# Expert products of a convolution with mixture of experts: plain fp32 in quarters of the array instead of split fp32r over all of it

### Which function is being tuned?

```python
def _L0_conv_ref(x, weight, bias):
    dqx, dqw = _fake_quant(x, weight)
    out = lax.conv_general_dilated(dqx, dqw, (1, 1), ((1, 1), (1, 1)), ...)
    return out + bias[None, :, None, None]
...
def _forward(x, gn_scale, gn_bias, Wg, w1, b1, w3, b3, w2, b2, sw1, sb1, sw3, sb3, sw2, sb2):
    xn = group_norm(x, gn_scale, gn_bias)
    t = jnp.transpose(xn, (0, 2, 3, 1)).reshape(-1, C)
    probs = jax.nn.softmax(t @ Wg, axis=-1)
    topw, topi = jax.lax.top_k(probs, 2)
    topw = topw / jnp.sum(topw, axis=-1, keepdims=True)
    gates = jnp.zeros((T, E), t.dtype).at[jnp.arange(T)[:, None], topi].set(topw)
    g = jnp.einsum('tc,eci->tei', t, w1) + b1[None]
    u = jnp.einsum('tc,eci->tei', t, w3) + b3[None]
    h = jax.nn.silu(g) * u
    ye = jnp.einsum('tei,eic->tec', h, w2) + b2[None]
    routed = jnp.einsum('tec,te->tc', ye, gates)
    shared = jax.nn.silu(t @ sw1 + sb1) * (t @ sw3 + sb3) @ sw2 + sb2
    moe_out = (routed + shared).reshape(B, H, W, C).transpose(0, 3, 1, 2)
    return x + moe_out
```

### What was edited?

All gate and up products are plain fp32, from the weights as they were loaded (`mstage`) and from one token tile `tok` in place of two fp32r tiles; the copies and subtractions that made high and low parts are gone. A product of a half `a` with one weight is now two 64x64 quarters. The down product is split over its 128 rows into two halves, which run in two successive steps, so a step has three rounds of four quarters: gate (4), up of a=0 (2) with the second half of an older down product (2), first half of a newer down product (2) with up of a=1 (2). Silu and the gated product are made over both halves at once in every step. The down products use the two `ye` banks by turns; the small products use the free bank of the up slot. `acc` has two sets of four tiles, the rings are longer, and the schedule of the small work is set in steps counted over all images. Routing uses eight fp32 products of 64x32 in place of eight of 128x128.

```diff
             def silu(p, k):
 
-                kk = STEPS * p + k
-                for a in range(2) if halves(k) else [slice(0, 2)]:
-                    done = 2 * kk + (a + 1 if halves(k) else 2)
-
-                    act.wait_ge(g_done, done)
-                    if kk > 1:
-
-                        act.wait_ge(h_done, done - 4)
-                    act.activation(s_sb[k % 2][:, a], g_slot(k)[:, a, 0:TN], ACT.Silu,
-                                   bias=b13_sb[:, expert_of(k), 0:1]).then_inc(s_done, 1 if halves(k) else 2)
+                kk = of(p, k)
+                act.wait_ge(g_done, kk + 1)
+                if kk > 1:
+
+                    act.wait_ge(h_done, kk - 1)
...
             def hidden(p, k):
 
-                kk = STEPS * p + k
-                for a in range(2) if halves(k) else [slice(0, 2)]:
-                    done = 2 * kk + (a + 1 if halves(k) else 2)
-
-                    dve.wait_ge(u_done, done)
-                    dve.wait_ge(s_done, done)
-                    if kk >= H_RING:
-                        dve.wait_ge(y_done, kk + 1 - H_RING)
-                    dve.scalar_tensor_tensor(h_ring(p, k)[:, a], u_slot(k)[:, a, 0:TN], b13_sb[:, expert_of(k), 1:2],
-                                             s_sb[k % 2][:, a], ALU.add, ALU.mult
-                                             ).then_inc(h_done, 1 if halves(k) else 2)
-
-            def mix(p, par, k):
-
-
-                kk, t, e = STEPS * p + k, tile_of(k), expert_of(k)
+                kk = of(p, k)
+                dve.wait_ge(u_done, kk + 1)
+                dve.wait_ge(s_done, kk + 1)
+                if kk >= H_RING:
+
...
 
                 aux_free(n, "route")
-
-                pe.wait_ge(th_done, th_parts(n))
-                pe.wait_ge(th_first, 2 * (TILES - HIGH_ON_POOL))
-                pe.wait_ge(tl_done, tok_parts(n, TILES, 1))
-                for g in range(GRP):
-                    t, a = g // 2, g % 2
-                    ins = pe.matmul(aux(n, "route")[:, 0:TN], wg_r[:, g].rearrange("p g h e -> p (g h e)"),
-                                    tok[par][a][:, t * TN:(t + 1) * TN], start=(g == 0), stop=(g == GRP - 1))
+                pe.wait_ge(wg_done, WG_PARTS)
+                pe.wait_ge(xn_first, len(XN_ON_V))
+                pe.wait_ge(xn_done, xn_parts(n))
+                for i in range(2):
+                    for a in range(2):
+                        for j in range(2):
+                            t, to = 2 * i + j, (2 * a + j) * 4 * E
+                            ins = pe.matmul(aux(n, "route")[to:to + 4 * E, 0:TN], wg_sb[a * C:(a + 1) * C, i, :],
+                                            tok[n % 2][a * C:(a + 1) * C, t * TN:(t + 1) * TN],
+                                            start=(i == 0), stop=(i == 1))
                 ins.then_inc(aux_done, 1)
...
-            def up(out, par, k, w, a):
-
-                for part in (HIGH, LOW):
-                    ins = pe.matmul(out[:, a, 0:TN], mw[:, expert_of(k), w, part, :], tok[par][a][:, tokens(k)],
-                                    start=(part == HIGH), stop=(part == LOW))
+            pe.wait_ge(we_in, WE_DMAS)
+
+            def up(out, kk, w, a):
+
+                p, k = divmod(kk, STEPS)
+                t, rows = tile_of(k), slice(a * C, (a + 1) * C)
+                for m in range(2):
+                    half = slice(m * C, (m + 1) * C)
+                    ins = pe.matmul(out[half, a, 0:TN], mstage[rows, expert_of(k), w, half],
+                                    tok[p % 2][rows, t * TN:(t + 1) * TN], start=True, stop=True)
                 return ins
 
-            def up_g(p, k, par, conv_before):
-                if p == 0 and k < TILES:
-
-                    if k < HIGH_ON_POOL:
-                        pe.wait_ge(th_done, tok_parts(0, k + 1, 1))
-                    else:
-                        pe.wait_ge(th_first, 2 * (k - HIGH_ON_POOL) + 2)
-                    pe.wait_ge(tl_done, tok_parts(0, k + 1, 1))
-                if p == 0 and k == TILES:
-                    pe.wait_ge(mw_low, NE)
-                if k < 2 and conv_before:
-
-                    pe.wait_ge(conv_read, TILES * (p + 1) + (TILES if k else 2))
+            def down(kk, r):
+
+                rows = slice(r * C, (r + 1) * C)
                 for a in range(2):
-                    if (k >= 2 or not conv_before) and STEPS * p + k >= 2:
-
-                        pe.wait_ge(h_done, 2 * (STEPS * p + k - 2) + a + 1)
-                    if k % RUN == 0 and not (k == 0 and conv_before):
-
-                        wait_bank(pe, STEPS * p + k - 1 - RUN + a)
-                    up(g_slot(k), par, k, GATE, a).then_inc(g_done, 1)
-
-            def up_u(p, k, par, conv_before):
-                if k < 1 and conv_before:
-
-                    pe.wait_ge(conv_read, TILES * (p + 1) + 3)
+                    ins = pe.matmul(down_bank(kk)[a * C:(a + 1) * C, 0:TN], w2_sb[rows, expert_of(kk % STEPS), :],
+                                    h_sb[kk % H_RING][rows, a, :], start=(r == 0), stop=(r == 1))
+                return ins
+
+            def whole_down(kk):
+
                 for a in range(2):
-                    if k >= 1 or not conv_before:
-
-                        pe.wait_ge(s_done, 2 * (STEPS * p + k - 1) + a + 1)
-                    up(u_slot(k), par, k, UP, a).then_inc(u_done, 1)
-
-            def down(p, k, at):
-                kk, place = STEPS * p + k, place_of(k)
-                before = STEPS * at[0] + at[1] - 1
-
-                if place < 2 and before < STEPS * N_IMG:
-
-                    pe.wait_ge(h_done, 2 * before + place + 1)
-                if place >= 2:
-                    wait_bank(pe, kk - RUN)
-                if place == 3:
-                    pe.wait_ge(aux_read, aux_before(*at))
-
-                pe.wait_ge(h_done, 2 * (kk + 1))
-                for a in range(2):
-                    ins = pe.matmul(down_bank(k)[a * C:(a + 1) * C, 0:TN], w2_sb[:, expert_of(k), :],
-                                    h_ring(p, k)[:, a, :], start=True, stop=True)
+                    ins = pe.matmul(down_bank(kk)[a * C:(a + 1) * C, 0:TN], w2_sb[:, expert_of(kk % STEPS), :],
+                                    h_sb[kk % H_RING][:, a, :], start=True, stop=True)
                 ins.then_inc(y_done, 1)
 
-            def body(p, par, prep, ahead):
-                n, npar = p + 1, 1 - par
-                if AUX_AT[p, "gates"] == (p, -1):
-                    gate_rows(p)
+            def gate_products(kk, conv_before):
+
+                if kk % STEPS < 2 and conv_before:
+
+                    pe.wait_ge(conv_read, TILES * (kk // STEPS + 1) + (TILES if kk % STEPS else 2))
+                if kk > 1:
+
+                    pe.wait_ge(h_done, kk - 1)
+                up(g_slot(kk), kk, GATE, 0)
+                up(g_slot(kk), kk, GATE, 1).then_inc(g_done, 1)
+
+            def up_and_second_half(kk, conv_before):
+
+                if kk % STEPS == 0 and conv_before:
+                    pe.wait_ge(conv_read, TILES * (kk // STEPS + 1) + 3)
+                if kk:
+
+                    pe.wait_ge(s_done, kk)
+                up(u_slot(kk), kk, UP, 0)
+                if kk > LAG:
+                    pe.wait_ge(first_done, kk - LAG)
+                    down(kk - LAG - 1, 1).then_inc(y_done, 1)
+
+            def first_half_and_up(kk):
+
+                if kk >= LAG:
+                    wait_bank(pe, kk - LAG - 2)
+                    pe.wait_ge(h_done, kk - LAG + 1)
+                    down(kk - LAG, 0).then_inc(first_done, 1)
+                if kk in AUX_AT.values():
+                    pe.wait_ge(aux_read, aux_up_to(kk))
+                up(u_slot(kk), kk, UP, 1).then_inc(u_done, 1)
+
+            for p in range(N_IMG):
+                conv_before = p + 1 < N_IMG
                 for k in range(STEPS):
-                    up_g(p, k, par, prep)
-                    up_u(p, k, par, prep)
-                    if p == 0 and k == FIRST_ROUTE:
-                        route(0, par)
-                    if p == 0 and k == FIRST_LOGITS:
-                        logits(0)
-                    if AUX_AT[p, "gates"] == (p, k):
-                        gate_rows(p)
-                    if prep and k == (AT_MEAN if p else FIRST_MEAN):
-                        group_mean(n)
-                    if prep and k == (AT_VAR if p else FIRST_VAR):
-                        group_var(n)
-                    if prep and k == AT_ROUTE:
-                        route(n, npar)
-                    if prep and k == AT_LOGITS:
-                        logits(n)
-                    for q, m in downs(p, k):
-                        down(q, m, (p, k))
-                if ahead:
-                    conv(p + 2, range(TILES))
-                if not prep:
-                    down(p, STEPS - 1, (p, run_of(STEPS - 1)))
-
-            for p in range(N_IMG):
-                body(p, p % 2, p + 1 < N_IMG, p + 2 < N_IMG)
+                    kk = of(p, k)
```

(170 more changed lines are left out.)

345 lines of the change are left out of this document (129 added, 216 removed).

### Where does the old version spend its time?

One profiled execution on the slowest core, in us unless ns is written; L12 is line 12 of the kernel. 1 busy time (PEld: TensorE's weight loads), 2 busy tenths in 40 slices (PEclk: granted clock), 3 DMA queues, 4 the chain that ended last, 5 costly groups with the idle time before them and its releaser, 6 DMA issues.

```text
span 471.4 us, 9076 instructions; the slowest of 8 cores (468.5 to 471.4 us)
## 1 busy us (share of the span) xinstructions
PE 378.5 (80%) x2096; PEld 297.7 (63%) x2096; DVE 336.3 (71%) x505; ACT 247.3 (52%) x422; POOL 241.8 (51%) x260
## 2 busy tenths in 40 slices
PE   0000000998999899899999999999999999999994
PEld 0000000897867687588768876986887778687782
DVE  1777767838778668957777688377867877676665
ACT  1000000266698677537885665478755555566562
POOL 7100510052010589898367677424875684477673
PEclk9999999999999999999999999999999999999998
DMA  7999999650003638626606080075063306706520
GB/s 207 319 328 327 322 327 320 196 138 2 2 1 89 144 68 207 155 85 145 158 1 154 20 205 18 9 173 120 1 155 80 77 18 145 155 2 155 119 54 17
DMA packets 11473, 61.52 MB, mean 131 GB/s; under 512 B 1568, under 2 KB 4128, under 8 KB 9248
## 3 DMA queue, kind: packets, MB, share of 16 engines
q1 hardware_dynamic: 10992, 59.01, 46.2%
q10 hardware_dynamic: 432, 1.94, 1.5%
HBM read 54.93 MB, written 3.61 MB: 124 GB/s over the span
## 4 chain that ended last, share of the span: by engine, by line
PE 71%; DMA 15%; DVE 7%; issue 3%; ACT 2%; POOL 1%; SPq 0%; POOLq 0%; DVEq 0%; ACTq 0%
PE slot L1426 42%; DMA amring<-in_x 15%; PE slot L1476 10%; PE ye L1476 9%; PE slot L1270 8%; DVE amall L937 3%; DVE h L1158 1%; PE ye L1343 1%; ACT s L859 1%; POOL pprod L683 1%; PE ye L1363 1%; DVE lg L1107 1%; PE ye L1353 1%; ACT yes L872 1%; POOL acc L697 0%
## 5 line engine op out<-in xcount | busy, mean ns | idle before, releaser
L859 ACT ACTIVATE s<-slot,packed 128x392 f32<-128x392 f32 (+1 forms) x252 | 148.4, 632 | 67.3 <-PE slot L1426 54.3
L1158 DVE SCALAR_TENSOR_TENSOR h<-slot,packed,s 128x392 f32<-128x392 f32 (+1 forms) x203 | 130.6, 679 | 52.2 <-ACT s L859 47.0
L1426 PE MATMUL slot<-toka,mw 128*128 128x392 f32 x576 | 155.3, 351 | 3.9 <-ACT yes L872 1.7
L1426 PE MATMUL slot<-tokb,mw 128*128 128x392 f32 x576 | 150.7, 343 | 0.0
L1426 PEld LDWEIGHTS slot<-toka,mw 128*128 128x128 f32 x576 | 101.6, 188 | 27.2 <-issue 26.3
L1426 PEld LDWEIGHTS slot<-tokb,mw 128*128 128x128 f32 x576 | 104.4, 188 | 3.2 <-issue 2.7
L683 POOL TENSOR_TENSOR pprod<-yes,amring 128x392 f32<-128x392 f32 x51 | 58.7, 1150 | 70.4 <-ACT yes L872 42.7
L697 POOL TENSOR_TENSOR acc<-acc,pprod 128x392 f32<-128x392 f32 x62 | 66.7, 1075 | 13.0 <-POOL pprod L683 12.6
L697 POOL TENSOR_TENSOR acc<-acc,prod 128x392 f32<-128x392 f32 x62 | 65.1, 1051 | 8.9
L937 DVE TENSOR_REDUCE amall<-amring 128x1 f32<-128x1568 f32 x28 | 50.0, 1786 | 18.7 <-DMA amring<-in_x 18.4
L1476 PE MATMUL slot<-h,w_sb 128*64 128x392 f32 x232 | 45.9, 505 | 1.4 <-DVE h L1158 1.4
(11 more groups left out here) (126 smaller groups left out, 365.9 us busy)
## 6 DMA issues: line engine op xcount, KB each, us to landing
amring<-gates_d SPq DMA_DIRECT2D x32, 784.0 KB, 10.6
amring<-in_x SPq DMA_DIRECT2D x29, 784.0 KB, 8.0
out<-acc SPq DMA_DIRECT2D x16, 196.0 KB, 10.8
xin<-in_x SPq DMA_DIRECT2D x3, 784.0 KB, 8.2
q_oth<-q_own SPq DMA_DIRECT2D x6, 391.5 KB, 9.3
amring<-in_x SPq DMA_DIRECT2D x3, 392.0 KB, 6.6
mstage<-in_w ACTq DMA_DIRECT2D x1, 1152.0 KB, 7.1
packed<-in_consts ACTq DMA_DIRECT2D x1, 456.0 KB, 9.3
```

The costliest lines, as they stand in the source:

```text
L859: act.activation(s_sb[k % 2][:, a], g_slot(k)[:, a, 0:TN], ACT.Silu, bias=b13_sb[:, expert_of(k), 0:1]).then_inc(s_done, 1 if halves(k) el ...
L1158: dve.scalar_tensor_tensor(h_ring(p, k)[:, a], u_slot(k)[:, a, 0:TN], b13_sb[:, expert_of(k), 1:2], s_sb[k % 2][:, a], ALU.add, ALU.mult). ...
L1426: ins = pe.matmul(out[:, a, 0:TN], mw[:, expert_of(k), w, part, :], tok[par][a][:, tokens(k)], start=(part == HIGH), stop=(part == LOW))
```

### What were the times without the change?

| | before |
|---|---|
| device time, median of 3 runs | 471.16 us (471.04 to 471.38) |
| the profiled execution: time, span of the slowest core | 472.91 us, 471.4 us |
| busy: TensorE, VectorE, ScalarE, GpSimd | 378.5, 336.3, 247.3, 241.8 us |
| chain that ended last: TensorE, DMA, VectorE | 71%, 15%, 7% |
| granted TensorE clock, mean of each core | 0.996 to 0.999 |
| GpSimd, product with the gate values (L683) | 51 times, mean 1150 ns |
| GpSimd, sums (L697) | 62 times 1075 ns, 62 times 1051 ns |
| ScalarE, copy of a down product (L872) | 56 times, mean 588 ns |
| TensorE busy in 390 to 460 us | 70.00 of 70.00 us |
| TensorE, VectorE busy in 130 to 210 us | 76.68, 61.70 of 80.00 us |

### What was predicted before the run?

The prediction took TensorE's expert steps to set the time between the convolutions: 471.2 us before, less 26 for shorter steps, less 6 for the first image, plus 2 for routing delays, gives 441 us, range 431 to 457.

### What happened to the run time?

The kernel now needs 7.1% more time.

The changed kernel took 503.8 us (median of 4 runs, 503.3 to 504.6; two further runs took 504.6 and 506.5) against 471.1 us before: a ratio of 1.071 with a 95% interval of 1.068 to 1.074, so it is 7% slower.

A forecast was written before the change was run, and what follows sets the result against it.

The forecast's parts named there:

- quarter rounds at the price of row halves: Expert steps: a quarter round costs 0.76 us, a step 2.28 us, steps grow 13 us, time 480 us; slower given 0.07.
- A round of four quarters costs 0.67 us, a step 2.01 us: Expert steps on TensorE: three rounds make 2.01 us for 2.19 before, saving 26 us over 144 steps.
- The other engines can follow: Expert steps: silu and gated product with an eviction or mix stay under 2.0 us a step; GpSimd needs 1.6 us.
- Image 0 gives 6 us more than the others: First image: it stood still for token parts and ran longer than the others, so 6 us more would go.
- 2 us back for small work: Expert steps: 2 us taken back for steps in which VectorE's routing work delays the pipeline.

### Why was the prediction wrong?

The forecast was 441 us, in a range of 431 to 457; measured were 503.8. It is 63 us off, in two nearly equal parts: 33 us are TensorE's clock, and 30 us a gain that did not come even at the full clock.

**The main cause: the granted clock, 33 us.** The forecast took the full clock for granted, since all eight cores had it before (0.996 to 0.999). With the rounds in four fp32 quarters most cores fell to 0.81 of 2.4 GHz, here from about 202 to 364 us and again from 405 us to the end. There a step takes 2.42 us, against 1.97 us on a core of the same execution that kept its clock, and 2.19 us before. That the data in the products have a part in it is shown by zeros: with the expert weights set to zero and every instruction of the steps kept, no core fell in any of 10 runs and the kernel took 471.1 us, 33 less. (With the gate values moved to VectorE as well, four cores did fall in one of four runs.) On the same chip the real weights, with a single-column product added to two of three steps, had six or eight cores fallen in each of four runs. And on a chip on which the kernel before took 474.1 us, the changed kernel itself took 469.6 us in a run in which no core fell. The rival that the forecast named, quarter rounds at the price of row halves (0.76 us, time 480 us), is wrong too: a round takes 0.66 us.

The Trainium skill, TensorE: Matmul & The Clock Gate, section Seeing it yourself (its warning on the peak-current limiter), states a third level of 13/16, 81.2%, which takes the whole die once three of its cores run dense matmuls, holds while the load lasts and is not tripped by operands of zeros. The traces agree on the level (0.81) and, but for that one run, on the zeros, though only the weights were zero here. They differ on the reach: cores 2 and 3 kept 0.98 and 0.99 while cores 0 and 1 of the same die had 0.89, so here cores fell in pairs. And the 0.81 did not last just as long as the load: it held for about 160 us at a time and then went, under the same steps.

**What exactly trips it is settled in part.** Not the pause before image 1: with that pause taken away cores fell at 121 us, in image 0. Not quarter products by themselves: with only the gate, up and routing products in quarters, in the old schedule at 2.17 us a step, no core fell in four runs (473.8 us). Not the mean length of a step by itself: with a single-column product in two of three steps (2.29 us a step, longer than the 2.19 before) six or eight cores still fell, once, for 160 us. Nor is the fall new with the change: in six of the 27 runs on record of the kernel before, with full-array fp32r products, two or four cores fell too, and those took 489 to 515 us. The change made it the rule where it was the exception. Which part of the new schedule does that (rounds without a gap, or down products in quarters), and why chips differ, stays open.

**Step by step.**

- *A round of four quarters costs 0.67 us, a step 2.01 us: right.* Measured 0.66 and 1.97 us at the full clock. With 36 steps an image, 144 x 0.21 gives 30 us, somewhat more than the 26 forecast.
- *The other engines can follow: wrong.* Their sums of work fit (silu 0.91 us, gated product 1.03 us, GpSimd's products and sums 1.3 us a step, for 1.6 forecast), but the place in a queue was not looked at. In image 0, GpSimd starts late and is behind; the gate values of image 1 stand behind its products and sums, and TensorE waited 6.5 us for them at 186 to 192 us, then came back at half clock. With zero weights in both, making these values on VectorE took 8.5 us away. Over the execution TensorE waited 11.4 us for gate values from GpSimd, which it never did before.
- *Image 0 gives 6 us more than the others: wrong.* On the core that kept its clock, from the end of the convolution of image 1 to the start of the next, it took 95.6 us against 91.1 before.
- *2 us back for small work: too little.* At the full clock, what a stretch takes beyond its steps (36 at 2.19 before, 36 at 1.98 after) grew from 12 to 24 us in image 0, from 4 to 8 in image 1, and from 11 to 17 in images 2 and 3. That is 22 us of the 30 gained. Part of it are waits (3.2 us of idle TensorE in image 1, 0.3 before), part changes of shape: a one-column product between quarter rounds costs 0.48 us (from the steps with such a product added), where it cost 0.14 us between full-array products.
- *The sum at the full clock.* 30 less 22 leaves 8 us, and that is what the core that kept its clock shows against the core of the kernel before once its 3 us earlier start is taken off (spans 460.5 and 471.4 us). That is the fastest core, and the slowest sets the time: with zero weights one execution had spans of 460.2 to 468.9 us. Of these 8.7 us about 4 are the lower mean clock (0.984 for 0.992, with more half clock behind the pauses) and about 1 a later start; the rest is not explained. So at the full clock the change gained nothing on that chip: 471.1 us with zero weights, 471.1 before.

### What carries over to other kernels?

A change of the products on all cores can cost TensorE's clock: run it once with zeros in place of the weights, and read the spans and clocks of all cores before the time of the slowest. Rounds of four fp32 quarters gained only where every product around them had the same shape: four steps took 7.9 us with all products in quarters, 8.67 with the down products left over all rows, and 8.74 before. And check, beside the sum of an engine's work, what stands ahead of a critical small operation in its queue.

### What was not expected of the hardware?

- A granted clock of 0.81 on real data, in pairs of cores (0 and 1 at 0.89 on average, 2 and 3 at 0.98 and 0.99, in one execution), held for about 160 us where the kernel did not end before (202 to 364, 204 to 364, 122 to 280 us), also while steps with rests ran.
- The fall is not the same on every chip: the changed kernel had six or eight cores fallen in every run of the comparison (503.8 us) and none in one of two runs on a chip on which the kernel before took 474.1 us (469.6 us); with only the gate values of images 1 to 3 moved to VectorE, cores on yet another chip fell already in image 0, in steps that the edit leaves as they were.
- The kernel before, with full-array fp32r products, is not safe from it: on one chip a pair of its cores fell in four of seven runs (489 us), on another four cores in one of 13 (515 us).
- Zero weights leave the instructions as they are and, in all 10 runs, kept the clock: 471.1 us against 503.8.
- Four quarter products in plain fp32 run fully side by side, 0.66 us for four of 392 columns, the time of a down pair in two column halves.
